# A graph network layer on one core: the node net's last layer column-tiled and moved, the sum turned back, the normalisation first on VectorE

**Trace summary.** The page is one execution under the profiler, slowest core; times in us unless marked ns, Lnnn a source line. Parts: engine busy times, 40 slices in busy tenths (PEclk is TensorE's granted clock), DMA queues, the critical chain, the costliest instruction groups (busy, mean ns, idle before and its releaser), DMA issues.

```text
span 914.6 us, 30436 instructions
## 1 busy us (share of the span) xinstructions
PE 889.2 (97%) x7901; PEld 803.0 (88%) x7901; DVE 776.4 (85%) x2818; ACT 448.3 (49%) x888; POOL 614.6 (67%) x604
## 2 busy tenths in 40 slices
PE   7899999999999999999999999999999999999985
PEld 6679989989989989998998998998999899899885
DVE  7348888889889888888888988988888888898887
ACT  1345545455555555554545555555555555555432
POOL 6777776777776776677677677677767777777300
PEclk9699999999999999999999999999999999999998
DMA  5578988988998988999898898989999889989763
GB/s 109 128 192 193 240 227 224 231 225 223 226 233 220 221 231 223 222 234 227 225 227 227 221 224 234 224 215 234 226 220 235 227 221 227 231 222 229 194 154 94
DMA packets 384827, 195.27 MB, mean 214 GB/s; under 512 B 186377, under 2 KB 362561, under 8 KB 384801
## 3 DMA queue, kind: packets, MB, share of 16 engines
q1 hardware_dynamic: 253447, 110.84, 51.7%
q10 hardware_dynamic: 112538, 64.83, 23.5%
q0 software_dynamic: 18816, 19.31, 10.3%
HBM read 143.04 MB, written 51.80 MB: 213 GB/s over the span
## 4 chain that ended last, share of the span: by engine, by line
PE 90%; DVE 5%; SPq 1%; issue 1%; DMA 1%; ACT 1%; ACTq 0%; DVEq 0%
PE ps_nh L831 20%; PE ps_new L809 17%; PE ps_nh L801 10%; PE ps_msg L782 9%; PE ps_s L733 7%; PE ps_eh L750 5%; PE ps_node L791 4%; PE ps_eh L770 3%; PE ps_eh L764 3%; PE ps_er L720 2%; PE ps_er L742 2%; PE ps_s L764 2%; PE ps_eh L752 1%; PE ps_eh L751 1%; PE ps_s L722 1%
## 5 line engine op out<-in xcount | busy, mean ns | idle before, releaser
L605 POOL DMA_INDIRECT edge_recv<-in_x,gather_ids x196 | 197.3, 1007 | 120.5 <-PE ps_s L722 68.9
L609 POOL DMA_INDIRECT sender<-in_x,gather_ids x196 | 214.7, 1095 | 59.7 <-issue 46.6
L614 POOL DMA_INDIRECT edge_recv<-in_x,gather_ids x196 | 200.6, 1023 | 60.0 <-issue 60.0
L831 PE MATMUL ps_nh<-onehot,windows 128*128 128x128 f32 x1568 | 216.3, 281 | 0.0
L831 PEld LDWEIGHTS ps_nh<-onehot,windows 128*128 128x128 f32 x1568 | 189.9, 191 | 11.9
L809 PE MATMUL ps_new<-wn_sb,nhid 128*128 128x64 f32 x1568 | 196.7, 269 | 1.3 <-ACT nhid L1016 0.7
L1016 ACT ACTIVATE nhid<-ps_nh,bn_c 128x512 f32<-128x512 f32 x196 | 134.3, 687 | 129.3 <-PE ps_nh L831 127.8
L809 PEld LDWEIGHTS ps_new<-wn_sb,nhid 128*128 128x128 f32 x1568 | 190.2, 192 | 2.3 <-ACT nhid L1016 2.2
L1314 DVE TENSOR_TENSOR y<-ps_new,xt 128x512 f32<-128x512 f32 x98 | 67.3, 686 | 62.7 <-PE ps_new L809 62.5
L1365 DVE TENSOR_TENSOR onehot<-place,in_block 128x1024 f32<-128x1024 f32 x98 | 119.8, 1223 | 0.0
L801 PEld LDWEIGHTS ps_nh<-node_t,wn_xx 64*128 64x128 f32 x1568 | 95.4, 188 | 21.8 <-issue 17.2
(11 more groups left out here) (131 smaller groups left out, 1248.5 us busy)
## 6 DMA issues: line engine op xcount, KB each, us to landing
windows<-messages SPq DMA_DIRECT2D x784, 65.0 KB
messages<-rec ACTq DMA_DIRECT2D x97, 260.0 KB
xt<-in_x SPq DMA_DIRECT2D x195, 128.0 KB
out<-res ACTq DMA_DIRECT2D x97, 256.0 KB
xwin<-in_x SPq DMA_DIRECT2D x196, 96.0 KB
rel_b<-rels SPq DMA_DIRECT2D x49, 256.0 KB
edge_recv<-in_edge_attr ACTq DMA_DIRECT2D x97, 128.0 KB
edge_recv<-in_x,gather_ids POOLq DMA_INDIRECT x392
```

The lines of the kernel that those rows point to most:

```text
L605: pool.indirect_dma_start(out=edge_recv[:, s, u, D:2 * D], out_offset=None, in_=x, in_offset=bass.IndirectOffsetOnAxis(ap=gather_ids[:, s, ...
L609: pool.indirect_dma_start(out=sender[:, s, u * D:(u + 1) * D], out_offset=None, in_=x, in_offset=bass.IndirectOffsetOnAxis(ap=gather_ids[: ...
L614: pool.indirect_dma_start(out=edge_recv[:, s, u, D:2 * D], out_offset=None, in_=x, in_offset=bass.IndirectOffsetOnAxis(ap=gather_ids[:, s, ...
L831: mm = pe.matmul(ps_nh2[w][:, :].rearrange("p (u b r) -> p b u r", u=U, b=U)[:, b, :, :], windows[:, 1 - s, U * w + b, 0:H], onehot[:, 1 - ...
```

**Old kernel.**

- median of 3 runs: 917.58 us (916.12 to 917.87)
- profiled execution: 916.33 us, span 914.6 us
- TensorE (PE) busy: 889.2 us, 97%
- weight loads (PEld) busy: 803.0 us, 88%
- VectorE (DVE) busy: 776.4 us, 85%
- ScalarE (ACT) busy: 448.3 us, 49%
- chain that ended last: PE 90%, DVE 5%
- mean granted TensorE clock: 0.986 of full speed

**Computes.**

```python
# x (100000, 64), edges (50000, 64), src and dst (50000,), dst sorted; H = 128
edge_in = concatenate([edges, x[dst], x[src]], axis=-1)
h = relu(edge_in @ We1 + be1)
new_edges = h @ We2 + be2
agg = segment_sum(new_edges, dst, num_segments=100000)
h2 = relu(concatenate([agg, x], axis=-1) @ Wn1 + bn1)
out = layernorm(x + (h2 @ Wn2 + bn2))        # over the 64 columns, eps 1e-5
```

**Patch.**

- `new_nodes` is called once a half, for both sets, in the step after the half's own, behind `hide_x` of the next half. The weights Wn2 (128x64) are now the stationary operand and the hidden layer the moving one: set 0 writes partitions 0 to 63 and set 1 partitions 64 to 127 of the bank `ps_msg`, which the edge messages use too.
- VectorE's `sum_nodes` adds bias and turned x to it in one instruction, into `sum_t` in SBUF; `turn_back` is four transposes on TensorE into `ps_new`, at the end of the step.
- VectorE takes mean and variance from `ps_new` and subtracts the mean from it, one step later than before, ahead of the other parts of its step.
- The second set's `add_messages` moves to the next step, behind `turn_x`. The turned x (`node_t`) has two buffers; loads of x wait for its turning instead of for the addition and are issued ahead of the windows.
- The node drain is one step longer (`LAST`), and some parts of ScalarE's step are reordered.

```diff
-            def new_nodes(h, w, first):
-                pe.wait_ge(n_relu, 2 * h + w + 1)
-                if w == 0 and not first:
-                    pe.wait_ge(n_added, h)
+            def new_nodes(h):
+                pe.wait_ge(n_relu, 2 * h + 2)
                 for u in range(U):
-                    mm = pe.matmul(ps_new[:, (w * U + u) * D:(w * U + u + 1) * D],
-                                   nhid[:, w, u * P:(u + 1) * P], wn2_sb[:, :], start=True, stop=True)
+                    for w in range(2):
+                        mm = pe.matmul(ps_msg[w * D:(w + 1) * D, u * P:(u + 1) * P], wn2_sb[:, :],
+                                       nhid[:, w, u * P:(u + 1) * P], start=True, stop=True)
                 mm.then_inc(n_new, 1)
+
+            def turn_back(h, first):
+                pe.wait_ge(n_summed, h + 1)
+                if not first:
+                    pe.wait_ge(n_centered, h)
+                for u in range(U):
+                    t = pe.transpose(ps_new[:, u * P:(u + 1) * P], sum_t[:, u * P:(u + 1) * P], ident[:, :])
+                t.then_inc(n_back, 1)
...
# TensorE, step
                         if edges_too and not turned_ahead(i, s):
                             turn_group(i, s)
-                        if has_half(i, s, -1):
-                            new_nodes(h - 1, 1, False)
                         if nodes_too:
                             pe.wait_ge(x_in[1 - s], 32 * (i - 2 + s))
                             turn_x(h, 1 - s, first)
+                        if has_half(i, s, -1):
+                            add_messages(h - 1, s, 1)
                         if edges_too and s == 0:
                             hide_edges(i, s)
                         elif edges_too:
                             hide_picked(i)
                         if nodes_too:
-                            hide_x(h, first)
-                            add_messages(i, s, 0)
+                            hide_x(h, 1 - s, first)
+                        if has_half(i, s, -1):
+                            pe.wait_ge(rec_made, 2 * i + s if edges_too else EG)
+                            new_nodes(h - 1)
+                        if nodes_too:
+                            pe.wait_ge(windows_in[1 - s], 16 * BLOCKS * (i - 2 + s))
+                            pe.wait_ge(onehot_made, h + 1)
+                            add_messages(h, 1 - s, 0)
...
                         if edges_too:
+                            if has_half(i, s, -1):
+                                pe.wait_ge(n_summed, h)
                             message_edges(i, s)
-                        if nodes_too:
-                            add_messages(i, s, 1)
-                            new_nodes(h, 0, first)
+                        if has_half(i, s, -1):
+                            turn_back(h - 1, half_is(i, s, 1))
...
# VectorE
-            def add_nodes(h, slot, first):
...
-                dve.tensor_tensor(y[:, :, :].rearrange("p w (u d) -> p w u d", u=U),
-                                  ps_new[:, :].rearrange("p (w u d) -> p w u d", w=2, u=U),
-                                  xt[:, slot, :, :, :].rearrange("p u w d -> p w u d"), ALU.add).then_inc(n_added, 1)
-                dve.wait_ge(n_added, h + 1)
-                dve.tensor_tensor(by_row, by_row, bn2_b[:, :].unsqueeze(1).to_broadcast([P, 2 * U, D]), ALU.add)\
-                   .then_inc(n_biased, 1)
+            def sum_nodes(h, slot, first):
+                dve.wait_ge(n_new, h + 1)
+                dve.wait_ge(node_copied, h + 1)
+                if not first:
+                    dve.wait_ge(n_back, h)
+                dve.scalar_tensor_tensor(out=sum_t[:, :], in0=ps_msg[:, :], scalar=bn2_c[:, 0:1], in1=node_t[:, slot, :],
+                                         op0=ALU.add, op1=ALU.add).then_inc(n_summed, 1)
+
+            def node_stats(h, first):
+                dve.wait_ge(n_back, h + 1)
                 for u in range(2 * U):
-                    st = dve.bn_stats(stats[:, u, :], by_row[:, u, :])
+                    st = dve.bn_stats(stats[:, u, :], ps_new[:, u * D:(u + 1) * D])
...
# VectorE, step
+                        if has_half(i, s, -2):
+                            node_stats(h - 2, half_is(i, s, 2))
+                            norm_nodes(h - 2, 1 - s, i - 4 + s)
                         if has_half(i, s, -1):
-                            add_nodes(h - 1, s, half_is(i, s, 1))
+                            sum_nodes(h - 1, s, half_is(i, s, 1))
                         if s == 0 and has_edges(i) and not is_first(i):
                             make_receivers_low(i)
                         if s == 1 and has_edges(i + 1):
                             make_picks(i + 1)
-                        if has_half(i, s, -1):
-                            norm_nodes(h - 1, s, i - 3)
+                        if has_edges(i):
+                            make_rec(i, s)
                         if has_half(i, s, 1):
                             make_onehots(h + 1, s, i - 2)
-                        if has_edges(i):
-                            make_rec(i, s)
...
# ScalarE, step
                         if nodes_too:
-                            copy_nodes(h, first)
+                            copy_nodes(h, 1 - s, first or half_is(i, s, 1))
+                        if has_half(i, s, -1):
+                            relu_nodes(h - 1, 1, half_is(i, s, 1))
+                        if has_half(i, s, -2):
+                            root_nodes(h - 2, half_is(i, s, 2))
...
-                        if has_half(i, s, -1):
-                            root_nodes(h - 1, half_is(i, s, 1))
+                        if edges_too and nodes_too and s == 0:
+                            halve_receivers(i)
                         if nodes_too:
-                            relu_nodes(2 * h, 0, first)
-                            relu_nodes(2 * h + 1, 1, first)
+                            relu_nodes(h, 0, first)
...
-                        if s == 1 and has_edges(i + 1):
-                            halve_receivers(i + 1)
```

More of the change, by code:

```diff
@@ L138, in gnn_resnorm @@
         bn1_c = sb("bn1_c", [P, 1])
-        bn2_b = sb("bn2_b", [P, D])
+        bn2_c = sb("bn2_c", [P, 1])
         end_ids = sb("end_ids", [P, EG, 2, U], I32)
@@ L184, in gnn_resnorm @@
         aggt = sb("aggt", [P, 4, U * H])
-        node_t = sb("node_t", [P, U * P])
+        node_t = sb("node_t", [P, 2, U * P])
         nhid = sb("nhid", [P, 2, U * P])
-        y = sb("y", [P, 2, U * D])
+        sum_t = sb("sum_t", [P, U * P])
         stats = sb("stats", [P, 2 * U, 6])
@@ L297, in gnn_resnorm @@
         n_new = sem("n_new")
-        n_added = sem("n_added")
-        n_biased = sem("n_biased")
+        n_summed = sem("n_summed")
+        n_back = sem("n_back")
         n_stats = sem("n_stats")
@@ L306, in gnn_resnorm @@
         n_normed = sem("n_normed")
-        NWEIGHTS = 16
+        NWEIGHTS = 17
         block = ctx.enter_context(nc.Block())
@@ L349, in gnn_resnorm @@
         UNROLLED = 3
-        LAST = (NPAIRS - 1 + LAG) // 2
+        LAST = (NPAIRS + 1 + LAG) // 2
         def fast_pairs(eng, step, ahead=0, behind=0):
@@ L433, in _ @@
                          (be2_c[:, :], be2.rearrange("(d o) -> d o", o=1)),
-                         (bn2_b[:, :], bn2.rearrange("(a d) -> a d", a=1).to_broadcast([P, D]))):
+                         (bn2_c[0:D, :], bn2.rearrange("(d o) -> d o", o=1)),
+                         (bn2_c[D:2 * D, :], bn2.rearrange("(d o) -> d o", o=1))):
                 sp.dma_start(w, a).then_inc(s_weights, 16)
@@ L495, in load_x @@
                     if reused:
-                        sp.wait_ge(n_added, h - 1)
+                        sp.wait_ge(n_turned, h - 1)
                     load_x_of_half(sp, h, slot)
@@ L505, in step @@
                             first = first_edges(h + 1)
+                        if load_next:
+                            load_x(h + 1, s, not (half_is(i, s, -1) or half_is(i, s, 0)))
                         if s == 0 and not (isinstance(i, int) and not 1 < i <= EPAIRS + 1):
@@ L519, in step @@
                                 load_receivers(i + 1)
-                        if load_next:
-                            load_x(h + 1, s, not (half_is(i, s, -1) or half_is(i, s, 0)))
                 fast_pairs(sp, step, ahead=1)
@@ L793, in turn_x, with hide_x @@
                 t.then_inc(n_turned, 1)
-            def hide_x(h, first):
+            def hide_x(h, slot, first):
                 pe.wait_ge(node_copied, h + 1)
@@ L801, in hide_x @@
                         pe.matmul(ps_nh2[w][:, u * P:(u + 1) * P], wn1_xx[w * D:(w + 1) * D, :],
-                                  node_t[w * D:(w + 1) * D, u * P:(u + 1) * P], start=(u == 0), stop=False)
-            def new_nodes(h, w, first):
-                pe.wait_ge(n_relu, 2 * h + w + 1)
-                if w == 0 and not first:
-                    pe.wait_ge(n_added, h)
```

(94 more changed lines are left out.)

**After the run.** Run time went up by 2.9%.

The changed kernel took 943.91 us (median of 4 runs, 941.75 to 946.42) against 916.98 us before: a ratio of 1.029, with a 95% interval of 1.027 to 1.031. It is 27 us slower, where 896 us were predicted. The profiled execution took 945.46 us.

A forecast was written before the change was run, and what follows sets the result against it. TensorE was taken to bound the kernel; 0.65 to 0.7 us saved by column pairs less 0.44 us for transposes gives 0.2 to 0.25 us a half, 20 to 24 us over 98: 896 us predicted, range 880 to 932.

The forecast's parts named there:

- time saved on TensorE is time saved: Whole kernel: TensorE, busy 97% of the span, bounds it, so its savings shorten the time if VectorE keeps up.
- The column pairs: New last layer on TensorE: sixteen paired instructions overlap, taking about 1.0 us against 1.68 us a half, saving 0.65 to 0.7.
- the four transposes: TensorE, turning the sum back: an added cost of 0.44 us a half, like those of x.
- net saving of 0.2 to 0.25 us a half: TensorE, new layer with the transposes' cost taken off: 20 to 24 us gained over 98 halves.
- pairs that do not overlap: New last layer: stays near 1.7 us, transposes add 43 us, time about 960 us; chance of slower 0.27.
- The sum that comes just in time: Edge group's record waits for VectorE's sum; if late, TensorE stalls a few tenths of a us each second step, half the gain.
- the longer drain: End of the run: one more step to drain, but DVE, which bounds there, has less to do; about even.

**Why the prediction was wrong.**

**The main cause.** The prediction took it that time saved on TensorE is time saved, as long as VectorE keeps up. It weighed TensorE and VectorE and left out SyncE, which issues the windows, x and the edge group's row loads one after another. In the kernel before, SyncE's stream was nearly as long as TensorE's: from 200 to 800 us it waited 6.7 us in 31 pairs of steps, 0.22 us in a pair of 17.52 us. After the change SyncE sets the pace, 17.98 us from its loads of x in one pair to those in the next, with no wait for TensorE listed from 200 to 800 us, and the chain that ended last is 54% SyncE, 13% TensorE. Two runs show that this is the cause. With the loads of x issued by ScalarE ahead of its last ReLU, and the rest of the program as it was, the changed kernel took 908.68 us instead of 943.91 us, with 76% of the chain on TensorE again. And the kernel before, given one more used read into registers per step of SyncE and no other work, went from 917.6 to 987.7 us.

**Why slower, and not only no faster.** In the changed kernel SyncE reads the window starts into registers for longer: the 98 reads add up to 79.4 us against 53.1 us, and these 26.3 us are nearly the 29.1 us by which the span grew. The time follows the reads wherever SyncE sets the pace. Over 42 pairs of the steady part, added up from the trace of one execution each, a pair took 18.14 us in the changed kernel, of which its two reads took 1.70 us; 17.98 and 1.41 us with the reads moved behind the loads of x (938.42 us in all); and 19.14 and 2.59 us in the kernel before with each read done twice. Without the reads that is 16.45, 16.57 and 16.55 us, nearly one number. In the kernel before, the pair took 17.52 us and its reads 1.06 us. So an estimate from these numbers: with reads as short as before, the changed kernel would need 16.45 + 1.06 = 17.5 us a pair, no less than the kernel before, as long as SyncE issues x. With x on ScalarE the reads stayed at 78 us in all and harmed nothing. What makes a read take up to 1.45 us instead of 0.52 us isn't settled; their place behind the edge group's loads is one part of it.

**The column pairs.** The prediction gave 1.0 us for the new last layer, sixteen instructions in pairs on the two halves of the array's columns, and 0.44 us for the four transposes that turn its sum back. They measured 1.02 and 0.43 us, against 1.68 us for the layer before, so the net saving of 0.2 to 0.25 us a half was right on TensorE. With the loads of x on ScalarE, ahead of its last ReLU, most pairs of steps took 17.04 us, 0.48 us less than before. The Trainium skill, "TensorEngine Tiling (Array Packing)", section "Theoretical Speedup", gives up to 2x where one dimension is at most 64; the trace shows 1.68 / 1.02 = 1.6 here. The condition that the prediction named for a slower kernel, pairs that do not overlap, did not come true; the kernel was slower by a way that it did not list.

**The sum that comes just in time.** TensorE may write an edge group's messages only when VectorE has taken its sum from the same bank. The prediction allowed a few tenths of a us of waiting for that in each second step, by VectorE's own length, half of the gain at most. The wait was there, 36.4 us in 41 places, but VectorE was late because it had stood 92.8 us for windows that SyncE issued late. With x on ScalarE, ahead of its last ReLU, TensorE's wait for the sum at the edge messages fell to 4.8 us, with VectorE's order unchanged. So VectorE's order was not the limit.

**The end of the run.** The prediction called the longer drain about even. From the start of the last pick of receivers to the end of the span, the kernel before needed 914.6 - 864.9 = 49.7 us, the changed one 943.7 - 890.7 = 53.0 us, and the changed one with x on ScalarE 905.7 - 852.0 = 53.7 us: 3 to 4 us more. TensorE's rows of the picks, whose last numbers are the first and last start (kernel before, then the changed one, then the changed one with x on ScalarE, ahead of its last ReLU):

```profile
L733 PE MATMUL ps_s<-pick,xparts x588: 272/276/455, 29.0 to 864.9; 128*128 128x128 f32 x196
```

```profile
L734 PE MATMUL ps_s<-pick,xparts x588: 272/276/455, 28.8 to 890.7; 128*128 128x128 f32 x196
```

```profile
L734 PE MATMUL ps_s<-pick,xparts x588: 272/275/454, 29.9 to 852.0; 128*128 128x128 f32 x196
```

Between these starts the steady part took 835.9 us before and 861.9 us in the changed kernel, so 26 of the 29 us were lost there. With x on ScalarE it took 822.1 us, a gain of 13.8 us out of the 20 to 24 us predicted for all of it; in five pairs TensorE still waited for the sum, 4.8 us in all, and single pairs took 18 us and more. The end longer by 4 us and a first start later by 0.9 us leave the 9 us between the two spans.

**What the loads' order has to do with it.** The change put x ahead of the windows on SyncE. That isn't the harm: put back behind the windows, with the rest of the change in place, the kernel took 1081.93 us, since x then stands behind windows that wait for a scatter which TensorE does only behind turning x (153.6 us of waiting for x).

**What to carry to other kernels.**

Before pricing a saving on the engine that is always busy, read how long the other streams wait in one period, the queues that only issue DMAs among them: a queue that waits 0.22 us in 17.5 us has no more than that to give, however small its work looks in a table of busy times, which does not count it. When such a queue sets the pace, move issues to an engine at a point where it waits anyway: the same loads, moved to ScalarE, gave 922.65 us at the end of its step and 908.68 us ahead of an instruction that was waiting. The Trainium skill, "DMA: Bandwidth & Descriptors", section "Issuing engines are not separate DMA queues", says that starting DMAs from several engines saves only the time to initiate them, and calls that time usually small; here it was worth 35 us.

**What the hardware showed beyond that.**

- An issue with a computed address costs SyncE 0.52 us from start to start for windows of 65 KB (eight in 4.11 us, the last one's issue included) and for the row loads of 96 KB (four in 1.92 us) alike, and 0.79 us for x, 128 KB (two in 1.34 us, of which the second issue is 0.54 us). Twenty-one loads of the first kind and four of x come to some 14 us of a pair's 18 us.
- The same read of eight numbers into registers took from 0.52 to 1.45 us. In the steady part of the kernel before it was short throughout; in the changed kernel 46 of the 98 took over 0.7 us. What sets this stays open.
